# Small early reads on ScalarE's DMA queue, and bias rows loaded behind its first table, in an 8-core cross-attention kernel

## The diff under test

ScalarE's queue first issues three small reads: 8 elements (32 bytes) of every eighth row of x_rows, w0q and w0k, 16 rows of each, into a new tile `touch` that nothing reads. The load of the bias rows moves from ahead of ScalarE's first table load to behind it. SyncE waits for the three small reads just before it stores the result.

```diff
+TOUCHED = 16
...
+        touch = sb("touch", [TOUCHED, 3, 8])
...
-        d_bv, d_rows_out, d_wk_first = sem("d_bv"), sem("d_rows_out"), sem("d_wk_first")
+        d_bv, d_rows_out, d_wk_first, d_touch = sem("d_bv"), sem("d_rows_out"), sem("d_wk_first"), sem("d_touch")
...
             sp.wait_ge(f2_add, 1)
+            sp.wait_ge(d_touch, 3 * 16)
             sp.dma_start(out, res[:, :]).then_inc(d_out, 16)
...
-            act.dma_start(flat(bv_s[:, :, :]), bv_rows).then_inc(d_bv, 16)
+            for i, src in enumerate((x_rows, w0q, w0k)):
+                act.dma_start(touch[:, i, :], src[0:P:P // TOUCHED, 0:8]).then_inc(d_touch, 16)
             act.wait_ge(consts, 2)
             load_table(ACT.Sqrt, 0)
+            act.dma_start(flat(bv_s[:, :, :]), bv_rows).then_inc(d_bv, 16)
```

## The program it belongs to

```python
a = layer_norm(ctx) * gamma + beta
Q, K, V = x @ Wq.T, a @ Wk.T, a @ Wv.T            # layer 0: 16 heads of 16
x = x + tanh(gate) * (softmax(where(mask, Q K.T * scale, -inf)) @ V) @ Wo.T
for l in (1, 2):                                   # 16 heads of 128
    h = layer_norm(x) * ln_scale + ln_offset
    q, k, v = h @ wq + bq, ctx @ wk + bk, ctx @ wv + bv
    k, v = concat(k, bias_k), concat(v, bias_v)
    x = x + (softmax(q k.T / sqrt(128)) @ v) @ wo + bo
x = x + gelu(layer_norm(x) @ w_fc1 + b_fc1) @ w_fc2 + b_fc2
```

## The kernel as it stood

| | |
|---|---|
| time, median of 3 runs | 152.08 us (151.6 to 153.22) |
| the profiled execution's own time | 149.91 us |
| its span, slowest core | 148.1 us (146.1 to 148.1 over the cores) |
| granted TensorE clock, by core | 0.981 to 1.000 |
| TensorE busy | 141.6 us, 96% of the span |
| VectorE, ScalarE, GpSimd busy | 104.3, 102.5, 72.1 us |
| chain that ended last, by engine | PE 63%, DMA 13%, ACT 7%, DVE 6%, issue 5%, SPq 3%, POOL 2% |
| DMA from 2 to 4, 4 to 6, 6 to 8 us | 178, 253, 202 GB/s |
| DMA from 10 to 12, 14 to 16 us | 313, 52 GB/s |

### Profiler output for the unedited kernel

The page is one execution under the profiler, slowest core; times in us unless marked ns, Lnnn a source line. Parts: engine busy times, 40 slices in busy tenths (PEclk is TensorE's granted clock), DMA queues, the critical chain, the costliest instruction groups (busy, mean ns, idle before and its releaser), DMA issues.

```text
span 148.1 us, 3316 instructions; the slowest of 8 cores (146.1 to 148.1 us)
## 1 busy us (share of the span) xinstructions
PE 141.6 (96%) x1096; PEld 128.7 (87%) x1096; DVE 104.3 (70%) x329; ACT 102.5 (69%) x278; POOL 72.1 (49%) x78
## 2 busy tenths in 40 slices
PE   7998997989999999999999999999999999999992
PEld 7976975758678999999999998998999999979892
DVE  1577878658565598968778956558989999843471
ACT  4567968397877579879767845856889667636650
POOL 5213665479351059838797950005869965300000
PEclk9999999999999999999999999999999999999999
DMA  4796697947499178987928952005848200000001
GB/s 97 214 242 259 166 298 238 304 171 237 157 264 279 68 231 198 236 280 181 344 100 215 332 232 82 0 0 175 321 128 232 73 4 0 0 0 0 4 0 35
DMA packets 9113, 23.69 MB, mean 160 GB/s; under 512 B 1216, under 2 KB 1856, under 8 KB 8840
## 3 DMA queue, kind: packets, MB, share of 16 engines
q1 hardware_dynamic: 9080, 23.45, 52.5%
q10 hardware_dynamic: 16, 0.03, 0.1%
HBM read 23.21 MB, written 0.26 MB: 159 GB/s over the span
## 4 chain that ended last, share of the span: by engine, by line
PE 63%; DMA 13%; ACT 7%; DVE 6%; issue 5%; SPq 3%; POOL 2%; ACTq 0%; DVEq 0%
PE ring L442 8%; PE a_ps L610 8%; DMA wv_raw<-wv 8%; PE ring L271 7%; PE ring L273 7%; PE ring L272 7%; PE pt_ps L516 5%; DMA wk_raw<-wk 5%; ACT pr L750 5%; DVE pr L907 3%; PE o_ps L271 3%; PE o_ps L273 3%; PE o_ps L272 3%; PE ring L696 3%; PE sc L273 2%
## 5 line engine op out<-in xcount | busy, mean ns | idle before, releaser
L1132 POOL TENSOR_TENSOR woL<-wo_raw,woH 128x512 fp32r<-128x512 f32 x15 | 19.2, 1280 | 26.4 <-DVE woH L947 26.4
L1124 POOL TENSOR_TENSOR wvL<-wv_raw,wvH 128x512 fp32r<-128x512 f32 x16 | 21.0, 1321 | 12.8 <-ACT wvH L741 12.8
L1124 POOL TENSOR_TENSOR wkL<-wk_raw,wkH 128x512 fp32r<-128x512 f32 x15 | 19.6, 1326 | 7.4 <-ACT wkH L741 7.2
L907 DVE TENSOR_SCALAR_CACHE_REDUCE pr<-pr,rs 128x256 f32<-128x256 f32 x48 | 21.1, 478 | 0.8
L271 PE MATMUL ring<-ctxH,wkH 128*128 128x256 f32 x64 | 19.1, 298 | 0.0
L273 PE MATMUL ring<-ctxH,wkL 128*128 128x256 f32 x64 | 17.9, 279 | 0.0
L272 PE MATMUL ring<-ctxL,wkH 128*128 128x256 f32 x64 | 17.9, 279 | 0.0
L750 ACT ACTIVATE pr<-sc,nb 128x257 f32<-128x257 f32 x32 | 14.9, 477 | 4.1 <-DVE nb L900 3.9
L758 ACT ACTIVATE pt<-pt_ps 128x512 f32<-128x512 f32 x24 | 14.3, 594 | 4.7 <-PE pt_ps L516 4.5
L442 PE MATMUL ring<-hT,wq_raw 128*128 128x128 f32 x128 | 16.9, 275 | 0.0
L923 DVE SCALAR_TENSOR_TENSOR kL<-ring,kH 128x512 fp32r<-128x512 f32 x16 | 11.0, 690 | 7.5 <-ACT kH L765 7.5
(11 more groups left out here) (136 smaller groups left out, 377.9 us busy)
## 6 DMA issues: line engine op xcount, KB each, us to landing
wv_raw<-wv SPq DMA_DIRECT2D x8, 512.0 KB, 7.4
wq_raw<-wq SPq DMA_DIRECT2D x8, 512.0 KB, 6.4
wo_raw<-wo SPq DMA_DIRECT2D x16, 256.0 KB, 5.2
wk_raw<-wk SPq DMA_DIRECT2D x7, 512.0 KB, 6.0
beta<-beta_rows SPq DMA_DIRECT2D x8, 256.0 KB
w_s<-w SPq DMA_DIRECT2D x2, 1024.0 KB, 8.0
wk_raw<-wk SPq DMA_DIRECT2D x2, 256.0 KB, 7.1
w0o_s<-w0o SPq DMA_DIRECT2D x1, 512.0 KB, 10.8
```

The costliest lines, as they stand in the source:

```text
L907: t = dve.tensor_scalar(pr[:, s % 2, h, 0:SEQ], pr[:, s % 2, h, 0:SEQ], rs[:, s % 2, h:h + 1], None, ALU.mult, ALU.add, accum_out=told[:, ...
L1124: pool.tensor_tensor(half(flat(lo[:, n % WSLOTS]), h), half(raw[:, n % 2, :], h), as_f32(half(flat(hi[:, n % WSLOTS]), h)), ALU.subtract). ...
L1132: pool.tensor_tensor(half(flat(woL[:, n % 2]), h), half(wo_raw[:, n % 2], h), as_f32(half(flat(woH[:, n % 2]), h)), ALU.subtract).then_inc ...
```

## Forecast, written ahead of the run

The opening was taken as bound by arrival of x and layer-0 weights and SyncE's in-order queue. Minus 0.3 to minus 1, plus 0 to plus 1, gave about 0.2 us less: 151.9 us, range 150.4 to 153.6 us.

## Measured

The edit cost 2.9% of the run time.

The changed kernel took 153.67 us (153.42 to 154.63, 4 runs) against 152.2 us (151.6 to 153.22, 4 runs) for the kernel before, 1.0% more by these medians. The ratio of this comparison is 1.0291, with a 95% interval of 1.0235 to 1.0346: slower. It is larger than the medians give, and the times listed do not show which executions of the kernel before it rests on. A second comparison, on one chip, gave 153.23 us (149.04 to 153.84, 12 runs) against 149.33 us (148.37 to 152.16, 17 runs), 2.6% more by medians, but a ratio of only 1.0067 (1.0022 to 1.0113). Ratios leave out executions over 1.5% above the same kernel's fastest, or with one die longer at a lower clock, so the second one keeps only the 4 of 12 in which no core's mean clock was under 0.98, and this document gives medians and counts over all executions beside it.

A forecast was written before the change was run, and what follows sets the result against it.

The forecast's parts named there:

- way to the slower side: Opening: late bias rows hold SyncE's queue 1.7 us, widening the lull before wv_raw, 153.8 us; slower by over 1%: 0.24.
- The slip of the bias rows: Opening: bias rows arrive near 6.3 us or later, beta_rows' write slips some 1.7 us; 0 to 1 us on the end.
- should vanish inside a busy queue: SyncE's queue: copies are read back only at 13.38 us, behind key weights landing at 12.7 us, hiding most of the slip.
- The issue of the bias rows: ScalarE's queue: moved from 0.74 us to near 3.9 us, arriving near 6.3 us or later.
- the added work on ScalarE: Before the first square root: three small issues and the moved bias issue overrun idle by about 0.3 us, mostly covered.
- The gain of 0.3 to 1 us from the small reads: Opening: touches start slow first reads of x, query and key weights early; 0.3 to 1 us, partly swallowed by later transfers.

## Afterwards

### Why the prediction was wrong

The prediction was 151.9 us in a range of 150.4 to 153.6 us, a little faster or the same. The kernel took 153.67 us, 1.5 us more than the kernel before in that comparison, and by medians 3.9 us more in a longer one on a single chip (12 against 17 executions).

**The main cause is a half clock on one to three of the eight cores, set off by a gap of TensorE in the opening.** In the profile of the changed kernel core 4 waited 2.19 us for w0v, the weights of layer 0's values, then ran from 13 to 20 us at a granted clock of 0.50 while busy throughout, and ended at 151.6 us, where the cores at full clock ended at 145.7 to 147.5 us. Over ten profiled executions, 80 cores, of the two kernels and their variants, a single gap of TensorE between 9 and 13 us was at least 1.96 us on 13 cores, and 11 of these fell to half clock. On the other 67 it was at most 1.60 us, and none fell in the opening. Moving w0v behind the first key weights in the kernel before, and nothing else, gave gaps of 2.09 to 3.02 us on all cores, six fallen cores, and 156.47 us at best, against 151.15 us at best for the kernel before on that chip.

In the longer comparison a core's mean clock was under 0.98 in 8 of 12 executions of the changed kernel and in 2 of 17 of the kernel before. In the first one it was so in all 4 executions of the changed kernel; the clocks of the kernel before are not known there. Where the clock fell is known from profiles alone: both of the changed kernel show it behind a gap of about 2 us in the opening, and leave means of 0.965 to 0.977, as the falls in the other executions do (0.964 to 0.977). Without such a core the changed kernel took 150.38 us against 149.23 us, with one 153.5 us (medians). So of about 4.2 us some 3.1 are the fall, and 1.15 us are there without it.

The prediction had no term for the clock; that is the step that failed. It treated a later transfer as a wait to be added, at most 1.7 us. The kernel before already had gaps up to 1.16 us before the product with w0v: it stood close to the fall, and another microsecond cost 3 to 5 us on the core that fell, not one. The prediction's way to the slower side, that the late bias rows hold SyncE's queue for their full 1.7 us, came to 153.8 us. That this is close to 153.67 us is luck, as the greater part of the loss has another cause.

The Trainium skill, "TensorE: Matmul & The Clock Gate", section "HAM oscillation — how this bites in real kernels", says that a DMA wait between groups of matmuls can put the engine back to the half rate, so that the next group starts cold. The traces here agree: 0.50 of full clock, and 26 matmuls in the stretch where the neighbour did 54.

**The slip of the bias rows was seen, and its price put at 0 to 1 us.** They were forecast to reach GpSimd at 6.3 us and the write of beta_rows, the copy that SyncE makes of them, to slip by 1.7 us; they were used at 5.12 to 6.69 us, and the write came at 6.44 to 7.98 us instead of 5.94 to 6.50 us. With the bias rows alone issued late (2.46 us), and no small reads, the executions without a fallen core took 150.21 us against 149.25 us, 0.96 us more, ratio 1.0064 (1.0016 to 1.0112, or 0.2 to 1.7 us). So the price lay near the upper end of the term. The argument that most of the slip "should vanish inside a busy queue" did not hold. ScalarE waited for wv 0, the first weights behind the write, until 15.85 us on the slowest core, and TensorE was busy 5.24 of the 6 us from 14 to 20 us, against 6.00 on the same core with the bias rows first.

**The issue of the bias rows was put at 3.9 us, behind the table load; it was 2.19 us.** The queue issued the load while the table was still being loaded (2.12 to 3.40 us). The move "behind the table" thus did next to nothing; what delayed the bias rows by 1.45 us was that three other issues stood ahead of them. That the added work on ScalarE would cost next to nothing held: its first square root began at 3.67 to 4.31 us, against 3.80 to 4.27 us.

**An effect that the trace of the kernel before already held was missed: SyncE's own issues were stretched.** There an issue of x, at 1.65 us, took up to 1.01 us instead of 0.43 us. In the changed kernel a stretched issue began between 3.5 and 4.7 us on seven of eight cores and took up to 1.98 us, right around the load of w0v. With the bias rows first and the small reads behind them no issue between that of x and the write of beta_rows took over 0.47 us in either of two profiles, and w0v was issued at 4.46 to 4.53 us on all cores. With the bias rows late and no small reads the stretch appeared as well, but lay mostly behind w0v. That the bias rows' own load stands in the way of SyncE's is the best reading of this; no run shows the mechanism. The Trainium skill, "DMA: Bandwidth & Descriptors", section "Issuing engines are not separate DMA queues", says that transfers from either engine run on the same 16 DMA engines and interleave. The traces agree in that SyncE's issues were slow while the load on ScalarE's queue was under way; the interleaving itself no row here shows.

**The gain of 0.3 to 1 us from the small reads did not come.** In the changed kernel x landed 3.3 to 4.2 us after its issue, against 3.5 to 4.6 us; w0q, the query weights, took 4.6 to 5.2 us against 3.7 to 5.0 us (in a second profile of it, 3.3 to 4.9 us and 3.8 to 5.3 us). With the bias rows late and no small reads at all x took 3.0 to 3.9 us in two profiles, so what x won is better put down to the bias rows being out of its way. With the small reads put behind the bias rows the ratio was 1.0006 (0.9961 to 1.0052), but there the read of x ran only 0.3 us ahead of its load, so that run shows that the reads cost nothing and not that they could never help.

**What stays open.** Each part alone, on another chip, showed a fallen core in 2 of 12 executions, where the kernel before itself showed one in 8 of 23; the changed kernel, with both parts, was not timed there. That both are needed is likely (12 of 16 executions elsewhere) and not shown. Whether the reads add to the stretch, or only set the bias rows' issue at 2.19 us instead of 2.46 us, was not separated. Keeping TensorE busy through the gap with products that nothing reads removed the half clock from the opening in one profile, but the chip that it ran on lowered the clock later in the kernel, so its worth in time is not measured. And a second fall, at 34 to 37 us behind a wait of only 1.00 us, stood on core 5 of the second profile of the changed kernel, which ended at 150.5 us; a core with a mean clock that fits it, 0.985 to 0.990, stood in 5 of 12 executions and in none of the 17 of the kernel before beside them, and its cause was not looked for.

### What to carry to other kernels

Before moving any transfer in an opening, find the longest gap of TensorE there and ask how much later the transfer that ends it may come: a wait that grows from 1.2 to 2.2 us can cost 3 to 5 us when the clock falls behind it, and moving one load ahead of another can just move the gap to the next consumer. On eight cores look at each core's clock in several executions and count how often one falls, since the slowest core is the time and one core in eight is enough. A small load that gates another engine's queue, as the bias rows gate SyncE here, keeps its place in front.

### What the runs showed of the hardware

- A gap of 1.96 us was followed by half clock, while gaps of 2.84 and 3.02 us on two other cores were not. In the opening no gap up to 1.60 us was followed by it, but near 34 us two cores fell behind waits of 1.00 and 1.09 us. The length of the gap alone does not decide.
- A DMA issue on ScalarE, placed in the program behind a table load of 1.28 us, went out 0.07 us after that load began.
- There is a second, milder loss of clock, with TensorE busy throughout and no gap before it. In the kernel before, cores 0 and 1 had it from about 62 us on, for some 15 us, and core 2 of the same die did not:

```profile
66.00:70.00 4.00, 4.00 (x32) 4.00 (x31) 3.30 (x12) 3.55 (x12) 3.08 (x5) 0.81 0.75 244
```
```profile
66.00:70.00 4.00, 4.00 (x37) 4.00 (x36) 3.53 (x12) 3.58 (x11) 3.29 (x5) 1.00 0.82 263
```

That is core 0, then core 2. The Trainium skill, "TensorE: Matmul & The Clock Gate", section "Seeing it yourself", tells of a peak-current limit at 13/16 of the clock once three cores of a die run dense matmuls, and for the whole die. The value of 0.81 agrees; that two cores of four had it and the other two did not disagrees, and the measurement decides. On one of the chips all four profiles show it on six or more cores, and every execution has cores with a mean clock near 0.98 or lower, which is why the times from that chip settle little.
